# Scores of one query tile split 384 + 256 instead of 512 + 128 over two PSUM banks

**Trace summary.** How to read it: one execution, slowest core, us unless ns; L and a number is a source line. 1 busy time by engine, 2 the same in 40 slices (tenths; PEclk the granted TensorE clock), 3 DMA queues, 4 the chain that set the end, 5 groups by cost and what they waited for, 6 DMA issues and landing times.

```text
span 734.2 us, 14324 instructions
## 1 busy us (share of the span) xinstructions
PE 667.7 (91%) x4496; PEld 604.6 (82%) x4496; DVE 491.5 (67%) x1421; ACT 397.2 (54%) x940; POOL 365.4 (50%) x313
## 2 busy tenths in 40 slices
PE   5567799999999999999999999999999999897895
PEld 5557699888988898889888988898889887787895
DVE  2665366666766676667666766666666677995895
ACT  3251344765475647564756465656565658544552
POOL 5622344835474548344844474457435634530563
PEclk9875599999999999999999999999999999999998
DMA  6153210451036103610361037103610382000000
GB/s 199 47 143 79 58 51 1 109 129 51 1 87 151 50 0 88 148 50 0 86 150 50 0 86 150 50 0 86 150 50 0 86 228 73 2 1 1 1 30 30
DMA packets 28720, 50.52 MB, mean 69 GB/s; under 512 B 8976, under 2 KB 19472, under 8 KB 28688
## 3 DMA queue, kind: packets, MB, share of 16 engines
q1 hardware_dynamic: 28688, 50.12, 27.3%
HBM read 15.50 MB, written 1.05 MB: 23 GB/s over the span
## 4 chain that ended last, share of the span: by engine, by line
PE 57%; DVE 16%; ACT 11%; issue 9%; POOL 4%; SPq 1%; DMA 0%; ACTq 0%; DVEq 0%; POOLq 0%
PE J L676 10%; PE J L678 9%; PE J L677 9%; DVE PTl L1059 4%; PE J L702 4%; ACT kvraw L1023 3%; PE SC L693 3%; PE SC L690 3%; PE SC L691 3%; PE SC L692 3%; ACT Pb L960 3%; PE SC L689 3%; POOL rstd L608 3%; DVE SC L1122 3%; ACT PTh L942 2%
## 5 line engine op out<-in xcount | busy, mean ns | idle before, releaser
L1059 DVE TENSOR_TENSOR PTl<-J,PTh 128x512 fp32r<-128x512 f32 (+1 forms) x192 | 102.2, 552 | 69.5 <-ACT PTh L942 68.9
L960 ACT ACTIVATE Pb<-SC,nm 128x128 f32<-128x128 f32 (+7 forms) x128 | 94.7, 740 | 56.3 <-DVE nm L1126 56.1
L1122 DVE CUSTOM_DVE_ANT_0 SC<-SC,mask 128x128 f32<-128x128 f32 (+7 forms) x128 | 97.3, 760 | 27.6 <-PE SC L693 25.3
L676 PE MATMUL J<-PTh,Vh 128*128 128x256 f32 x320 | 89.0, 278 | 6.8 <-DVE PTl L1059 6.7
L942 ACT ACTIVATE PTh<-J 128x512 fp32r<-128x512 f32 (+1 forms) x192 | 87.3, 492 | 10.4 <-PE J L702 9.6
L702 PE MATMUL J<-ident,Pb 128*128 128x128 f32 x576 | 88.2, 280 | 5.2 <-ACT Pb L960 5.1
L677 PE MATMUL J<-PTl,Vh 128*128 128x256 f32 x320 | 90.2, 282 | 0.0
L678 PE MATMUL J<-PTh,Vl 128*128 128x256 f32 x320 | 90.0, 281 | 0.0
L702 PEld LDWEIGHTS J<-ident,Pb 128*128 128x128 f32 x576 | 64.4, 142 | 12.4 <-ACT Pb L960 5.3
L676 PEld LDWEIGHTS J<-PTh,Vh 128*128 128x128 f32 x320 | 61.0, 191 | 12.3 <-DVE PTl L1059 9.2
L689 PE MATMUL SC<-KNh,QNh 128*128 128x512 f32 (+1 forms) x192 | 69.3, 361 | 0.0
(11 more groups left out here) (268 smaller groups left out, 1935.9 us busy)
## 6 DMA issues: line engine op xcount, KB each, us to landing
KD<-RKh SPq DMA_DIRECT2D x32, 256.0 KB, 4.5
KL<-RKl SPq DMA_DIRECT2D x32, 256.0 KB, 5.0
KX<-KX SPq DMA_DIRECT2D x16, 256.0 KB, 2.3
QX<-QX SPq DMA_DIRECT2D x16, 256.0 KB, 2.4
QS<-RQh SPq DMA_DIRECT2D x16, 256.0 KB, 3.9
QS<-RQl SPq DMA_DIRECT2D x16, 256.0 KB, 4.5
r_kv<-in_L_attn_W_ckv SPq DMA_DIRECT2D x8, 384.0 KB, 3.4
r_qn<-in_L_attn_W_qT SPq DMA_DIRECT2D x16, 128.0 KB, 2.7
```

The source lines that it names most:

```text
L676: mm(o, lhsT=wh, rhs=xh, start=start, stop=False)
L960: act.activation(Pb[i % 2][:, w], SC[i % 2][:, w], ACT.Exp, bias=nm[:, i % 2:i % 2 + 1], scale=SCALE, accum_out=sm[:, b, i:i + 1]).then_in ...
L1059: dve.tensor_tensor(o, i, h.bitcast(F32), ALU.subtract).then_inc(done[kind], 1)
L1122: dve.tensor_tensor_reduce(out=SC[i % 2][:, w], in0=SC[i % 2][:, w], in1=mask[:, 128 * (7 - i):S], scale=1.0, scalar=LOW, op0=ALU.add, op1 ...
```

**Timings so far.**

| | before |
|---|---|
| median of the timed runs | 735.93 us |
| the profiled execution | 736.02 us |
| its span | 734.2 us |
| PE (TensorE matmul) busy | 667.7 us, 91% |
| PEld (weight load) busy | 604.6 us, 82% |
| DVE (VectorE) busy | 491.5 us, 67% |
| ACT (ScalarE) busy | 397.2 us, 54% |
| matmuls L689 to L693, 192 each | 69.3, 66.8, 66.9, 66.6, 66.7 us |

**Computes.**

```python
q = jnp.concatenate([q_nope, q_pe], axis=-1)
k = jnp.concatenate([k_nope, k_pe], axis=-1)
scale = 1.0 / math.sqrt(NOPE + ROPE)
scores = jnp.einsum('bhqd,bhkd->bhqk', q, k) * scale
causal = jnp.triu(jnp.ones((S, S), dtype=bool), k=1)
scores = jnp.where(causal[None, None], -jnp.inf, scores)
probs = jax.nn.softmax(scores.astype(jnp.float32), axis=-1).astype(q.dtype)
attn = jnp.einsum('bhqk,bhkd->bhqd', probs, v)
```

**Modification.** The fifth query tile (`i == 4`, 640 keys) writes its scores at columns 128 to 768 of its buffer instead of 0 to 640. The bank border at column 512 then cuts its keys into 384 and 256, where it cut them into 512 and 128. The mask step and the exponential read the scores at the shifted place. All other tiles keep their place and their pieces.

```diff
+SHIFT = [128 if i == 4 else 0 for i in range(T)]
+PIECES = [[slice(max(0, 512 * c - SHIFT[i]), min(512 * c + 512 - SHIFT[i], 128 * (i + 1))) for c in range((i + 4) // 4)]
+          for i in range(T)]
...
-                o, q = SC[i % 2], tile(i)
-                for c in range(CHUNKS[i]):
-                    k = slice(512 * c, min(512 * c + 512, 128 * (i + 1)))
+                q = tile(i)
+                for k in PIECES[i]:
+                    o = SC[i % 2][:, SHIFT[i]:SHIFT[i] + S - SHIFT[i]]
                     mm(o[:, k], lhsT=QNh[b][:, q], rhs=KNh[b][:, k], start=True, stop=False)
...
-                        act.activation(Pb[i % 2][:, w], SC[i % 2][:, w], ACT.Exp, bias=nm[:, i % 2:i % 2 + 1],
+                        s = slice(SHIFT[i], SHIFT[i] + 128 * (i + 1))
+                        act.activation(Pb[i % 2][:, w], SC[i % 2][:, s], ACT.Exp, bias=nm[:, i % 2:i % 2 + 1],
                                        scale=SCALE, accum_out=sm[:, b, i:i + 1]).then_inc(exp_done, 1)
...
-                        w = slice(0, 128 * (i + 1))
+                        s = slice(SHIFT[i], SHIFT[i] + 128 * (i + 1))
                         hold(dve, sc_ready, T * u + i + 1)
-                        dve.tensor_tensor_reduce(out=SC[i % 2][:, w], in0=SC[i % 2][:, w], in1=mask[:, 128 * (7 - i):S],
+                        dve.tensor_tensor_reduce(out=SC[i % 2][:, s], in0=SC[i % 2][:, s], in1=mask[:, 128 * (7 - i):S],
```

**After the run.** The kernel needs nearly the same time, 0.43% less.

The changed kernel takes 733.64 us (median of 9 runs, 730.99 to 734.84), the kernel before 736.18 us (9 runs, 734.15 to 738.24). The ratio is 0.9957, 95% interval 0.9941 to 0.9973: 3.2 us less, the interval reaching from 2.0 to 4.3 us. The profiled execution has a span of 732.4 us against 734.2 us.

A forecast was written before the change was run, and what follows sets the result against it. The prediction took TensorE's stream in the head loop as the bound: 0.19 us saved per head, 16 times, is 3.0 us, less a tenth to a fifth for waits leaves 2.6 us, giving 733.3 us, range 731.8 to 735.9.

The forecast's parts named there:

- What bounds it: Head loop: TensorE sets the time, busy 69.97 of 72.00 us; shortening its stream shortens the kernel by nearly as much.
- The price of the short pieces: Fifth tile's score matmuls: 128-column pieces cost nearly like 256; 1.65 us before, 1.46 us after, 0.19 us saved per head.
- What waits would eat: TensorE's waits for evictions and exponentials, about 2 us idle in 72, take a tenth to a fifth of the saving.
- The sum: Fifth tile over all heads: 0.19 us 16 times, 3.0 us, of which 2.6 us is left after waits.
- The way to the other side: Shifted reads cost VectorE and ScalarE some 0.2 us each per head, giving 739.3 us; slower by over 0.5%: chance 0.06.

**Why the prediction was right, and which of its steps missed.**

The fifth tile is the one whose 640 keys are cut differently. TensorE's cost of it is taken from the first of its ten score matmuls to the second matmul behind them. A pair of heads is one turn of the loop; its first head is called even, its second odd.

- **The outcome.** Forecast were 733.3 us, 2.6 us less, and most likely a gain under 0.5%; measured were 733.64 us, 3.2 us less, and a ratio of 0.9957 (0.9941 to 0.9973). The main cause is that a matmul of 128 columns costs TensorE's stream what one of 256 costs, so the 128 columns that the cut moves from each long matmul to a short one are nearly free there. Computing 256 columns where 128 were needed cost 0.03 us for five matmuls, and the kernel took 735.91 against 735.46 us (ratio 0.9997, 0.9981 to 1.0014).
- **What bounds it.** The forecast said that TensorE's stream sets the time in the loop. It does in the even heads, whose fifth tile is 0.25 us shorter (1.96 to 1.71 us).
- **The price of the short pieces.** The forecast took five of them at 0.50 us by their start records and came to a saving of 0.19 us a head. This saving was too small. The first record behind a long matmul comes after 0.05 us, but the load for the next one then takes its full 0.11 us, and the matmul behind the last short one steps by 0.28 instead of 0.23 us. The true saving is 0.25 us a head where TensorE bounds it. That it is the load was shown by halving its width for three of the five short matmuls: with 64 instead of 128 weight columns their step fell from 0.11 to 0.06 us and the kernel took 733.93 against 735.75 us (ratio 0.9977, 0.9960 to 0.9994). The Trainium skill says on its page "TensorE: Matmul & The Clock Gate", section "LDWEIGHTS (loading the stationary operand)", that a load takes its columns divided by 1.2, in ns; worked out, that is an estimate of 107 ns for 128 and 53 ns for 64 columns. The traces agree, with steps of 0.11 and 0.06 us from one load to the next (the load records themselves last 0.19 and 0.14 us).
- **What waits would eat.** The forecast gave them a tenth to a fifth of the saving; this is the step that failed. They take all of it in every odd head, that is half. There TensorE runs from one wait for ScalarE (transposes of normalised keys and values) to the next (the transposes that need the exponential of the fourth tile), and the fifth tile's scores lie between. From its first score matmul to the matmul behind those transposes it is 2.13 us before and 2.14 us after, and in the last odd head the wait grew from 0.41 to 0.61 us. With a ScalarE copy ahead of that exponential cut from 512 to 256 columns, this stretch fell to 1.93 us in the changed kernel and stayed at 2.12 to 2.15 us in the kernel before. The average idle of 2 us in 72 hid this: in the kernel before the transposes started without a gap, yet the exponential ended only 0.07 us ahead of them (359.16 against 359.23 us), and in the changed kernel, where they wait for it, the distance is 0.06 us.
- **The sum, and the luck in it.** Forecast were 16 x 0.19 = 3.0 us less a little, 2.6 us. The traces show less: eight even heads would give 8 x 0.25 = 2.0 us, but a pair of heads fell by 0.19 us (74.06 to 73.87), which is 8 x 0.19 = 1.5 us; the other 0.05 us a pair was lost between the odd head and the next even one, and why was not followed. The span of the profiled executions fell by 1.8 us, of which 0.5 us lies ahead of the first fifth tile (it starts at 95.10 us before and at 94.62 us after), where the kernels do the same. The timed runs say 3.2 us, with 2.0 us at the end of the interval; the changed kernel with its matmuls in turns took 733.35 against 735.46 us, ratio 0.9969 (0.9952 to 0.9985). Whether the timed runs hold something beyond the 1.5 us stays open; the kernel before itself had medians of 736.18, 735.46 and 735.75 us in three groups of runs. So it is in part luck that the forecast lies so near the measured time: by the traces it should have been about half the 3.0 us.
- **The way to the other side.** That VectorE and ScalarE would pay for the shifted place did not happen: with the scores shifted but cut 128 and 512 the kernel took 736.0 against 735.46 us, ratio 1.0009 (0.9993 to 1.0025).

**What to carry to other kernels.**

Cut a row of matmuls so that no piece streams fewer columns than its weight load takes time; here 256 columns and 128 columns cost the same, with full weights of 128 columns. Before counting a saving once for each place where it is made, look at what follows each place. Where TensorE stands between two waits for another engine, its saving there is zero. That holds even if it shows no idle time now: compare the end of the other engine's work with the start that needs it, and with the same distance at a place where there is a wait. And judge a short matmul up to the second matmul behind it, not by the distance of two start records.

**What the runs showed of the hardware.**

- A weight load of 128x128 values steps by 0.11 us and one of 128x64 by 0.06 us, at a granted clock of full speed (1.00 in the loop, the level of 2.4 GHz); a matmul of 512, 384 and 256 columns steps by 0.23, 0.175 and 0.12 us.
- No load started more than one matmul ahead in this stream: with pieces of 512 and 128 columns in turns a pair cost 0.34 us (0.23 + 0.11), and the whole tile 1.95 us against 1.96 us with the pieces apart.
- The start record of a matmul can lie some 0.06 us behind the start of its own weight load (the load at 317.40 us, its matmul at 317.46 us, with half-width loads ahead), less than the 0.11 us that such a load takes; its duration is then longer by as much (0.45 against 0.39 us for 512 columns behind a short matmul).
